# An adaptive-LayerNorm block on one core: value row placed in PSUM, bias rows spread by TensorE, another load and slot order, and the loop of eight slots written out

## What was changed

The loop is written out as 16 more slots in the program. The value row of a batch, broadcast to 128 partitions in SBUF, is copied to PSUM by VectorE (place_v_row), and weigh_v reads it there one slot later; the load of the next such row waits for the copy. The three attention biases are loaded as single rows and spread over the partitions by TensorE with a row of ones, in place of broadcast loads. The loads are issued in another order, and those of Wv and Wo move from ScalarE's queue to SyncE's. Every engine's order within a slot changes, and some lags by one (project_f, kv_product, exp_q, weigh_v, y_moments, scales). The core of the diff; the orders of the other slots and of ScalarE change in the same manner (VectorE's old order is in the listing above):

```diff
+        bias_row = sb("bias_row", [1, 3 * D])
+        one_row = sb("one_row", [1, 2 * D])
...
+        v_placed = b_s[:, 256:256 + D]
...
         def run(engine, start, first, slot, last, end, drain):
 
-            for s in range(PEELED):
+            for s in range(NPAIR):
                 n = s % UNROLL
-                (start if s < START else first)(Slot(s - n, (s - n) // PPB, n, lambda lag, s=s: s >= lag))
-            with engine.Fori(PEELED // UNROLL, NPAIR // UNROLL) as i:
-                for n in range(UNROLL):
-                    slot(Slot(i * UNROLL, i * (UNROLL // PPB), n, lambda lag: True))
+                order = start if s < START else first if s < PEELED else slot
+                order(Slot(s - n, (s - n) // PPB, n, lambda lag, s=s: s >= lag))
             for n in range(drain):
                 (last if n < LAST else end)(Slot(NPAIR, BATCH, n, lambda lag, n=n: n < lag))
...
+            def rows(w):
+                return w.rearrange("(c p) n -> p c n", p=P)
+
             sp.dma_start(c_in, c).then_inc(loaded["c"], 16)
+            for n, r in enumerate((bk, bq, bo)):
+                sp.dma_start(bias_row[:, n * D:(n + 1) * D], r.rearrange("(a d) -> a d", a=1)
+                             ).then_inc(loaded["bias_row"], 16)
+            sp.dma_start(xin[:, 0], x_pairs[0]).then_inc(x_loaded[0], 16)
             sp.dma_start(wmod_sb[:, :, 0:2 * D], wmod_v[:, :, 0:2 * D]).then_inc(loaded["wmod_sa_ca"], 16)
-            sp.dma_start(xin[:, 0], x_pairs[0]).then_inc(x_loaded[0], 16)
             sp.dma_start(xin[:, 1], x_pairs[1]).then_inc(x_loaded[1], 16)
-            for tile, r in ((k_bias, bk), (y_bias, bo)):
-                sp.dma_start(tile[:], r.rearrange("(a d) -> a d", a=1).to_broadcast([P, D])
-                             ).then_inc(loaded["tiles"], 16)
-            sp.dma_start(bq_t[:], bq.rearrange("(m p) -> p m", p=P), allow_slow_non_contiguous=True
-                         ).then_inc(loaded["tiles"], 16)
             sp.dma_start(xin[:, 2], x_pairs[2]).then_inc(x_loaded[2], 16)
             sp.dma_start(wmod_sb[:, :, 2 * D:], wmod_v[:, :, 2 * D:]).then_inc(loaded["wmod_rest"], 16)
-            sp.dma_start(wf[:], w_ffn.rearrange("(c p) n -> p c n", p=P)).then_inc(loaded["wf"], 16)
-            for p in range(3, RING):
+            sp.dma_start(xin[:, 3], x_pairs[3]).then_inc(x_loaded[3], 16)
+            sp.dma_start(w_in[:, :, 2 * D:], rows(wv)).then_inc(loaded["wv"], 16)
+            sp.dma_start(wf[:], rows(w_ffn)).then_inc(loaded["wf"], 16)
+            sp.dma_start(xin[:, 4], x_pairs[4]).then_inc(x_loaded[4], 16)
+            sp.dma_start(wo_sb[:], rows(wo)).then_inc(loaded["wo"], 16)
+            for p in range(5, RING):
                 sp.dma_start(xin[:, p], x_pairs[p]).then_inc(x_loaded[p], 16)
...
             def load_v_row(at):
                 b, bb = at.b, (at.r // PPB) % 2
                 if reused(b, 2):
-                    sp.wait_ge(S["wv_ready"], b - 1)
+                    sp.wait_ge(S["v_placed"], b - 1)
                 else:
                     sp.wait_ge(setup["v_dram"], 16)
...
-            g.memset(q_bias[:], 1.0)
+            g.memset(one_row[:], 1.0)
...
-            def bias_tiles():
-                pool.wait_ge(loaded["tiles"], 16 * 3)
+            def bias_rows():
+                pool.wait_ge(loaded["bias_row"], 16 * 3)
                 pool.wait_ge(setup["constants"], 2)
-                done(g.tensor_tensor(k_bias[:], k_bias[:], q_bias[:, 0], ALU.add))
-                g.tensor_tensor(q_bias[:], q_bias[:], bq_t[:].unsqueeze(2).to_broadcast([P, DC, TOK]), ALU.add
-                                ).then_inc(setup["bias_tiles"], 1)
+                g.tensor_tensor(bias_row[:, 0:2 * D], bias_row[:, 0:2 * D], one_row[:], ALU.add
...
 
             def slot(s):
-                s.per_batch(gated_weight, 6)
-                s.per_batch(gated_weight_low, 9)
                 s.pair(x_plus_shift, 5)
+                s.pair(h_low, 0)
                 s.pair(quantised, 8)
                 s.pair(dequantised, 8)
+                s.pair(h2_scaled, 7)
+                s.pair(normalised_k, 1)
+                s.pair(h2_shifted, 7)
+                s.per_batch(gated_weight_low, 8)
+                s.per_batch(gated_weight, 5)
...
 
             act.wait_ge(setup["c_psum"], 1)
             a.activation(c_t[:, 0], b_q[:, 0:DC * BATCH], ACT.Exp, scale=-1.0).then_inc(setup["exp_c"], 1)
-            act.dma_start(w_in[:, :, 2 * D:], wv.rearrange("(c p) n -> p c n", p=P)).then_inc(loaded["wv"], 16)
-            act.dma_start(wo_sb[:], wo.rearrange("(c p) n -> p c n", p=P)).then_inc(loaded["wo"], 16)
...
@@ -622,8 +623,9 @@
                 if reused(p, 1):
                     act.wait_ge(S["k_ready"], p)
                 else:
-                    act.wait_ge(setup["bias_tiles"], 1)
                     act.wait_ge(setup["k_open"], 1)
+                    a.activation(k_bias[:], b_k[:, 0:D], ACT.Copy).then_inc(S["k_seeded"], 1)
+                    return
                 a.activation(b_k[:].rearrange("p (t d) -> p t d", t=PAIR),
                              k_bias[:].unsqueeze(1).to_broadcast([P, PAIR, D]), ACT.Copy).then_inc(S["k_seeded"], 1)
...
             def open_k():
-                pe.wait_ge(setup["w_hi"], 1)
-                pe.wait_ge(setup["ident_r"], 1)
-                open_bank(b_k).then_inc(setup["k_open"], 1)
+                pe.wait_ge(setup["bias_rows"], 1)
+                for t in range(PAIR):
+                    last = mm(b_k[:, t * D:(t + 1) * D], one_row[:, 0:P], bias_row[:, 0:D],
+                              start=(t == 0), stop=True, skip_group_check=True)
+                last.then_inc(setup["k_open"], 1)
 
             def open_q():
                 pe.wait_ge(setup["silu_t"], 1)
-                pe.wait_ge(setup["w_hi"], 1)
-                pe.wait_ge(setup["ident_r"], 1)
-                open_bank(b_q).then_inc(setup["q_open"], 1)
+                pe.wait_ge(setup["bias_rows"], 1)
+                for m in range(DC):
+                    last = mm(b_q[:, m * TOK:(m + 1) * TOK], bias_row[:, D + m * P:D + (m + 1) * P], one_row[:, 0:TOK],
+                              start=(m == 0), stop=True, skip_group_check=True)
+                last.then_inc(setup["q_open"], 1)
 
             def open_y():
                 pe.wait_ge(setup["gates"], 1)
-                open_bank(b_y).then_inc(setup["y_open"], 1)
+                pe.wait_ge(setup["bias_rows"], 1)
+                for t in range(PAIR):
+                    last = mm(b_y[:, t * D:(t + 1) * D], one_row[:, 0:P], bias_row[:, 2 * D:],
+                              start=(t == 0), stop=True, skip_group_check=True)
+                last.then_inc(setup["y_open"], 1)
...
             def slot(s):
-                s.pair(transpose_xd, 10)
+                s.per_batch(kv_product, 7)
+                s.pair(project_f, 11)
                 s.per_batch(m_product, 7)
                 s.pair(project_k, 2)
+                s.pair(transpose_xd, 10)
                 s.pair(project_y, 7)
                 s.pair(transpose_x, 1)
                 s.pair(accumulate_g, 3)
                 s.pair(project_q, 4)
-                s.per_batch(kv_product, 6)
-                s.pair(project_f, 10)
 
...
+                s.pair(project_y, 7)
+                s.once(sb_cb_rows, 3)
...
+                s.once(gate_rows, 1)
...
-                s.once(sb_cb_rows, 4)
...
+            def place_v_row(at):
+                b, bb, r = at.b, (at.r // PPB) % 2, at.r
+                dve.wait_ge(v_loaded[bb], 16 * (b // 2 + 1) if isinstance(b, int) else at.base * 2 + 16 * (r // UNROLL + 1))
+                if reused(b, 1):
+                    dve.wait_ge(S["wv_ready"], b)
+                v.tensor_copy(v_placed, v_bc[:, bb]).then_inc(S["v_placed"], 1)
+
             def weigh_v(at):
-                b, bb, r = at.b, (at.r // PPB) % 2, at.r
+                b, bb = at.b, (at.r // PPB) % 2
                 if isinstance(b, int) and b == 0:
                     dve.wait_ge(loaded["wv"], 16)
-                dve.wait_ge(v_loaded[bb], 16 * (b // 2 + 1) if isinstance(b, int) else at.base * 2 + 16 * (r // UNROLL + 1))
+                dve.wait_ge(S["v_placed"], b + 1)
                 dve.wait_ge(S["cs_ready"], b + 1)
                 if reused(b, 1):
                     dve.wait_ge(S["kv_psum"], b)
                 for cc in range(DC):
                     last = v.scalar_tensor_tensor(out=wv_b[:, cc], in0=w_in[:, cc, 2 * D:], scalar=cs[:, bb, C_CV + cc:C_CV + cc + 1],
-                                                  in1=v_bc[:, bb], op0=ALU.mult, op1=ALU.add)
+                                                  in1=v_placed, op0=ALU.mult, op1=ALU.add)
                 last.then_inc(S["wv_ready"], 1)
...
             def slot(s):
+                s.pair(y_moments, 8)
+                s.pair(k_sums, 3)
+                s.per_batch(weigh_v, 7)
+                s.pair(scales, 10)
+                s.chain(add_eps, 1)
```

(22 more changed lines are left out.)

## What the kernel has to compute

```python
def _mx_quantize(t, eps=1e-30):          # blocks of 32
    blocks = t.reshape(rows, K // 32, 32)
    scales = jnp.maximum(jnp.max(jnp.abs(blocks), axis=-1) / 7.5, eps)
    return _nearest_on_grid(blocks / scales[..., None], _GRID), scales    # FP6 E2M3 grid

def attn(x, ...):                        # 16 heads of 16, no softmax
    q = elu(split(x @ Wq + bq)) + 1.0
    k = elu(split(x @ Wk + bk)) + 1.0
    v = split(x @ Wv + bv)
    k = k / sqrt(sum(k * k, -1) + 1e-6)
    out = join((q @ k.T) @ v) @ Wo + bo
    return layernorm(x + out, 1e-6) * gamma + beta

def ffn(x, weight, bias):
    return dequant(_mx_quantize(x)) @ dequant(_mx_quantize(weight)).T + bias

mod = silu(c) @ wmod                     # c: (8, 256), wmod: (256, 1536)
sa, ca, ga, sb, cb, gb = split(mod, 6)
ga, gb = (sign * max(abs, 0.25) of each)
h = layernorm(x, 1e-5) * (1 + ca) + sa   # x: (8, 1024, 256) f32
x = x + ga * attn(h, ...)
h = layernorm(x, 1e-5) * (1 + cb) + sb
x = x + gb * ffn(h, ffn_weight, ffn_bias)
```

## Where the time went without the edit

| | us |
|---|---|
| median of 3 runs | 397.23 |
| lowest and highest of them | 393.44, 397.45 |
| the profiled execution | 393.52 |
| its span | 391.8 |
| TensorE busy | 346.9 (89%) |
| VectorE busy | 325.8 (83%) |
| GpSimd busy | 286.6 (73%) |
| ScalarE busy | 284.4 (73%) |

### One profiled run, no edit

One profiled execution on the slowest core, in us unless ns is written; L12 is line 12 of the kernel. 1 busy time (PEld: TensorE's weight loads), 2 busy tenths in 40 slices (PEclk: granted clock), 3 DMA queues, 4 the chain that ended last, 5 costly groups with the idle time before them and its releaser, 6 DMA issues.

```text
span 391.8 us, 7758 instructions
## 1 busy us (share of the span) xinstructions
PE 346.9 (89%) x2186; PEld 305.3 (78%) x2186; DVE 325.8 (83%) x1051; ACT 284.4 (73%) x592; POOL 286.6 (73%) x258
## 2 busy tenths in 40 slices
PE   4578878889999999999999979999999998877877
PEld 4246667778999899898899869889998897766656
DVE  4457875889999999999999869999999889978851
ACT  3347776887999799878997859878998896453431
POOL 4112426488988798879888977889888988687672
PEclk9999999999999999999999989999999999999999
DMA  7800022200121312131213112221113010301011
GB/s 219 320 1 16 1 85 69 108 28 2 56 67 55 135 56 67 56 135 56 69 55 136 55 34 62 60 100 54 68 68 119 28 43 27 110 30 52 28 54 54
DMA packets 14196, 27.77 MB, mean 71 GB/s; under 512 B 1816, under 2 KB 4424, under 8 KB 14160
## 3 DMA queue, kind: packets, MB, share of 16 engines
q1 hardware_dynamic: 12944, 26.29, 19.8%
q10 hardware_dynamic: 1088, 1.05, 0.9%
q0 software_dynamic: 128, 0.03, 0.1%
HBM read 18.92 MB, written 8.45 MB: 70 GB/s over the span
## 4 chain that ended last, share of the span: by engine, by line
POOL 30%; DVE 26%; issue 22%; PE 10%; DMA 7%; ACT 2%; SPq 1%; POOLq 0%; DVEq 0%; ACTq 0%
POOL late L443 6%; POOL late L450 6%; POOL t L458 5%; DVE stats L1323 4%; POOL h_lo L416 4%; DMA bc<-bc_rows 3%; PE b_k L914 3%; DMA late<-in_L_wmod_dram 3%; POOL kn L424 3%; POOL late L436 3%; DVE stats L1237 2%; POOL late L467 2%; DVE b_y L1344 2%; DVE b_s L1308 2%; PE b_g L920 2%
## 5 line engine op out<-in xcount | busy, mean ns | idle before, releaser
L974 PE MATMUL b_g<-kn,xn 128*128 128x256 f32 x256 | 60.6, 379 | 0.0
L914 PE MATMUL b_y<-m_sb,q_t 128*128 128x256 f32 x232 | 59.7, 380 | 0.0
L436 POOL TENSOR_TENSOR late<-xin,bc 128x512 f32<-128x512 f32 x32 | 41.1, 1285 | 18.7 <-DMA bc<-bc_rows 18.7
L458 POOL TENSOR_TENSOR t<-late,inv 128x512 fp8e4<-128x512 f32 x32 | 33.6, 1051 | 25.8 <-DVE inv L1394 25.8
L974 PEld LDWEIGHTS b_g<-kn,xn 128*128 128x128 f32 x256 | 46.3, 190 | 5.1
L424 POOL TENSOR_TENSOR kn<-kk,rstd 128x512 f32<-128x512 f32 x32 | 34.1, 1064 | 18.5 <-DVE rstd L1280 18.5
L416 POOL TENSOR_TENSOR h_lo<-h,h_hi 128x512 fp32r<-128x512 f32 x28 | 36.0, 1286 | 13.8 <-ACT h_hi L618 13.8
L450 POOL TENSOR_TENSOR late<-late,bc 128x512 f32<-128x512 f32 x32 | 40.9, 1277 | 2.5
L914 PEld LDWEIGHTS b_y<-m_sb,q_t 128*128 128x128 f32 x232 | 39.6, 190 | 3.0
L443 POOL TENSOR_TENSOR late<-late,bc 128x512 f32<-128x512 f32 x32 | 41.2, 1287 | 0.9 <-ACT late L576 0.9
L576 ACT ACTIVATE late<-late,shift,rstd 128x256 f32<-128x256 f32 x64 | 35.0, 594 | 7.8 <-DVE shift L1287 7.5
(11 more groups left out here) (165 smaller groups left out, 1107.6 us busy)
## 6 DMA issues: line engine op xcount, KB each, us to landing
xin<-in_L_attn_x_dram SPq DMA_DIRECT2D x32, 256.0 KB, 3.6
out_dram<-late SPq DMA_DIRECT2D x32, 256.0 KB, 2.0
bc<-bc_rows SPq DMA_DIRECT2D x8, 768.0 KB, 4.3
late<-in_L_wmod_dram SPq DMA_DIRECT2D x1, 1024.0 KB, 11.6
v_bc<-v_rows_d SPq DMA_DIRECT2D x8, 128.0 KB, 3.5
late<-in_L_wmod_dram SPq DMA_DIRECT2D x1, 512.0 KB, 4.1
w_in<-in_L_attn_Wk_dram ACTq DMA_DIRECT2D x1, 256.0 KB, 2.8
w_in<-in_L_attn_Wq_dram ACTq DMA_DIRECT2D x1, 256.0 KB, 4.4
```

Source lines behind the costliest of these rows:

```text
L436: g.tensor_tensor(pair(xs[:, r % 2]), xin[:, r % RING], row(B_SHIFT, r), ALU.add).then_inc(S["xs_ready"], 1)
L458: g.tensor_tensor(blocks(t8[:]), blocks(h2[:]), inv[:, r % 2].unsqueeze(2).to_broadcast([P, PAIR * NBLK, QBLOCK]), ALU.mult, saturate=Fals ...
L914: return mm(dst, lhs, rhs, start=False, stop=last, is_transpose=is_transpose, skip_group_check=True)
L974: last = mm(bank_g[:, m * D:(m + 1) * D], xn[:, r % 4, t, m * P:(m + 1) * P], kn[:, r % 2, t], start=(r % PPB == 0 and t == 0 and m == 0), ...
```

## Timing with the edit

New time over old: 0.9623, so faster.

The changed kernel takes 380.79 us (median; 379.47 to 382.72) against 396.3 us before (median of four runs; 393.44 to 397.45) on the same chip: ratio 0.9623, interval 0.955 to 0.9696. The profiled execution took 381.63 us, its span is 379.9 us; against the profiled execution of before the span fell by 11.9 us.

The account below looks back on a forecast made before the run. TensorE was taken to set the pace mid-run, VectorE nearly as full; from 397.2 us, minus 4.4 (loop), 4.0 (start), 1.6 (steady slots), plus 0.5 (value row) gave 387.7 us. Predicted: 387.5 us, between 380.5 and 393.5.

Parts of the forecast that it names:

- The loop's jump: Four slots around the loop's jump take 44.07 us against 39.65 us; written out, minus 4.4 us, all on the path.
- The start: Before the first k projection and at the broadcast rows, TensorE and GpSimd wait 10.3 us; 4 us counted as won.
- one of its two reasons: Start: value and output weights queue behind the large modulation load, bias loads shrink; TensorE's wait there was 4.2 us.
- The other reason: Start: shift and scale rows made about two slots earlier; GpSimd's wait for the broadcast rows was 6.1 us.
- Steady slots: Value product and projection of f between long dependences: a third of 0.61 us idle in eight batches, minus 1.6 us.
- The value row: Copying the value row adds eight short VectorE operations; plus 0.5 us allowed.
- The end: The end drains in another order; nothing counted.
- The other side: VectorE waits 0.55 us longer in 27 steady slots, giving 15 us back, near 402 us; slower by over 1%: 0.05.

## Looking back

### Why the prediction was right, and where its sum was short

The forecast was faster, 387.5 us with a range from 380.5 to 393.5 us; the kernel takes 380.79 us, just inside the range's lower end. The main cause of the measured gain is that the program no longer jumps. Writing out the loop, alone, took the kernel before from 395.62 to 388.02 us (7.6 us), and putting the loop back into the changed kernel cost 5.3 us. The second cause is the broadcast rows that are made earlier in the start: holding them back in the changed kernel, all else kept, cost 4.4 us (385.21 us without its longest run, against 380.79 us). From the written-out kernel of before (388.02 us) to the changed one with the rows held back (385.21 us) all other parts together gave 2.8 us. These are differences of medians whose runs spread over 3 to 6 us, so the parts are known to a few microseconds.

- **The loop's jump, forecast 4.4 us.** The mechanism was right, the size right for the profiled execution and too small for the medians. Written out, the step at the jump from one exp_k (ScalarE's operation behind the k projection of each pair) to the next fell from 13.72 to 9.55 us and the profiled span by 4.5 us; with the jump VectorE's stand of 2.97 us had passed through GpSimd to TensorE, which stood 2.44 us and then ran at a granted clock of 0.50; the median fell by 7.6 us, with an interval of the ratio (0.9761 to 0.9888) that reaches down to 4.4 us. The term was read from one execution, and that one lay below the median of its kernel (393.52 against 396.3 us). Its mean granted clock was 0.996, that of the seven runs compared with the written-out kernel 0.983 to 0.987, and written out 0.991 to 1.000: without the jump the kernel loses less time at the lower clock, and the execution that was read had lost less than most.
- **What the stall at the jump is.** VectorE stood 2.97 us at the jump, and 2.45 us with the loop put back into the changed kernel, with no wait on another engine shown. The Trainium skill, "Runtime: NRT & Kernel Launch", section "Instruction fetch mechanics", says that a taken branch whose target lies outside the two blocks of instructions at hand has to wait until a DMA has fetched the target's block. The stand without a shown wait agrees with that; that it was the fetch, no row here shows.
- **The start, forecast 4 us.** The sum of the term was short, and one of its two reasons gave little. TensorE's wait for the large modulation load did go, and the first exp_k came 3.89 us earlier, although the wait for the smaller load ahead of it grew from 2.8 to 4.9 us. By the fourth exp_k only 0.25 us was left. TensorE's products of q's bias row (1.13 us) now stand among these pairs, and the granted clock fell there, to 0.50 between 24 and 26 us: two groups of products took 2.94 and 2.58 us that took 1.88 and 1.96 us before, 1.7 us together. In the trace with the rows held back, whose clock stayed at 1.00 there, the fourth exp_k came 1.4 us earlier than before (41.27 against 42.68 us). So by the fourth exp_k the start without the earlier rows had given 0.3 to 1.4 us; the order of the loads alone no run tried. The other reason held and was under-sized: x_plus_shift, which waits for the rows, stands ahead of h_low in GpSimd's fixed order, so the wait held back the k projections of the following pairs. Of the 5.93 us that pair 9 comes earlier, 3.1 us go with the rows: held back, pair 9 came that much later.
- **Steady slots, forecast 1.6 us.** Not shown as a lasting gain. One batch ran in 38.22 us where it took 39.87 us, but between pair 22 and pair 31 the changed kernel gave back 2.5 us (13.24 to 10.72 us ahead). Beside the kernel before with only the loop written out nothing is left of the gain: from pair 9 to pair 31 that one takes 217.41 us, the changed kernel 217.84 us. VectorE now waits for x, 10.5 us in ten waits. Loading x one slot earlier removed that wait and put pair 25 3.8 us ahead, but the time fell by only 1.1 us, inside the spread. In its profiled execution 1.55 us went in the drain, where the granted clock fell to 0.50, and 1.25 us between pairs 25 and 31, whose reason stays open.
- **The value row, forecast as a cost of 0.5 us.** Wrong in sign for the kernel before: alone it saved 1.9 us (392.54 against 394.47 us). In the new order it makes no measurable difference (379.98 us without it). The step that failed counted the eight copies and not the operations that become shorter: in one batch the two operations of weigh_v took 2.16 us beside GpSimd's work with both tensors in SBUF, and 0.87 us with one of them in PSUM.
- **The end, counted at nothing.** It gave 1.2 us: the lead grew from 10.72 us at pair 31 to 11.9 us at the end of the span.
- **The other side, VectorE slowed by the new order to about 402 us.** Waits of VectorE did come, those for x, but not their size: from pair 9 on no batch after took more than 40.7 us.

Of the sum's error, 387.7 against 380.8 us, 0.9 us is the starting value (397.2 against 396.3 us), the loop's term holds 1 to 3 us (5.3 to 7.6 against 4.4 us) and the start's about 2 us (5.93 us by pair 9 against 4 us). The rest lies in the steady slots, the value row, the end and the spread of the runs, and is not told apart.

### What to carry to other kernels

In a pipeline with a fixed order on each engine, a late one-time input is paid by whatever stands behind its first reader; look for the reader that stands ahead of work on the critical path, and make its input earlier, ahead of tuning the steady slots. The one jump of this loop cost a stand of VectorE of 2.5 to 3.0 us, and in one of the two traces a slower TensorE behind it: compare the step across the jump with the same step of a later batch, and take the size from several executions, with their granted clocks, not from one. A wait that the trace shows in the middle, as that for x here, is not yet a gain at the end. And two traces differ by where the clock fell: before a difference between them is put down to an edit, compare the granted clock of the same stretch.

### What the runs showed of the hardware beyond the expected

Operations of VectorE with both tensors in SBUF got 2 to 3.4 times longer beside GpSimd: the two of weigh_v took 2.1 to 2.9 us together in seven batches of the kernel before, in one of them 2.16 us next to a GpSimd operation that itself took 1.46 us, and 0.87 us with the row in PSUM or while GpSimd stood. This agrees with the Trainium skill, "SBUF — State Buffer", section "Who interferes with whom": a VectorE instruction with two SBUF inputs contends with a GpSimd instruction that reads SBUF.

After 2 us in which TensorE stood at the jump, the granted clock was 0.66 and then 0.50, the 1.2 GHz level, in two windows of 2 us; in the changed kernel with the loop put back the jump's stall came without it. The clock fell in other places too: in the start of the changed kernel's profiled execution two groups of products took 1.7 us longer than the same groups in the run with the rows held back (2.94 and 2.58 us against 1.88 and 1.97 us).
